# A graph network and its mixture-of-experts routing, laid into one unrolled pass over the groups

## What was changed

The two stages become one loop over 16 + 5 passes, unrolled on TensorE, VectorE, ScalarE and GpSimd (before, the first stage was a loop of the engine, two groups a turn). In pass `g` the first stage works on group `g`; routing normalises and transposes group `g-2`, computes the hidden layer of `g-3` (its last chunk one pass later), the logits, the choice and the places of `g-4`, and scatters `g-5`. Each piece of routing is put behind a certain tile `t` of the first stage. PSUM is divided anew: bank 0 holds adjacency transposes and aggregates in turn, bank 6 the output of the first stage (before: banks 6 and 7 in turn), bank 1 every hidden chunk (before: banks 5 and 6 in turn), bank 7 the transposed rows, the logits and the ranks in turn. WORK grows by 512 words and keeps the routing tensors apart from those of the first stage. The weights of routing, prepared at the end of the first stage before, are prepared at the end of pass 1.

```diff
+LAG = 5
 # TensorE
             def a_transpose(g):
-                reached(pe, A["adj_lo"], g.n)
+                reached(pe, A["agg_lo"], g.n)
             def a_aggregate(g):
-                    dst = PS[:, 1, t * P:(t + 1) * P]
+                    dst = PS[:, 0, t * P:(t + 1) * P]
+            def b_transpose(g):
+                pe.wait_ge(B["xn"], g.n + 1)
+                reached(pe, B["pos"], g.n - 1)
+                four_transposes(7, lambda t: XN3[:, bass.ds(g.n * PER + t, 1), :].rearrange("p a b -> p (a b)"), B["xT"])
+            def b_hidden(g, c):
+                pe.wait_ge(B["xT_lo"], g.n + 1)
+                reached(pe, B["gelu"], g.n * CH + c)
+                s = slice(c * P, (c + 1) * P)
+                product(PS[:, 1, :], (FW1[0][:, s], FW1[1][:, s]), (B_XH, B_XL)).then_inc(B["h"], 1)
+            def b_logits(g):
+                pe.wait_ge(B["gelu"], g.n * CH + CH)
+                if g.plus(1).live():
+                    pe.wait_ge(B["xT_lo"], g.n + 2)
+                reached(pe, B["pos"], g.n)
...
+            def b_rank(g):
+                pe.wait_ge(B["onehot"], g.n + 2)
...
             def a_body(g):
                 for t in range(PER):
+                    if t == 0 and g.plus(-4).live():
+                        b_hidden(g.plus(-4), CH - 1)
+                    if t == 1 and g.plus(-4).live():
+                        b_logits(g.plus(-4))
+                    if t > 0 and g.plus(-3).live():
+                        b_hidden(g.plus(-3), t - 1)
                     if t == 2 and up.live():
                         a_aggregate(up)
...
-                            reached(pe, A["x1"], g3.n - 1)
-                        dst = PS[:, 6 + g3.parity, t3 * D:(t3 + 1) * D]
+                            reached(pe, A["x1"], g3.n)
+                        dst = PS[:, 6, t3 * D:(t3 + 1) * D]
...
+                    if t == 2 and g.plus(-4).live():
+                        b_rank(g.plus(-4))
+                    if t == 3 and g.plus(-2).live():
+                        b_transpose(g.plus(-2))
+                if g.n == 1:
+                    late_transposes()
+                    pe.wait_ge(prep_done, 5)
-            over_groups(pe, a_body, 2, 1)
-            for n in range(GROUPS):
-                b_body(Group(0, n))
+            for n in range(GROUPS + LAG):
+                a_body(Group(0, n))
 # VectorE, in a_body
+                    if t == 3 and g.plus(-1).live():
+                        a_out(g.plus(-1))
...
-                    if t == 3 and g.plus(-1).live():
-                        a_out(g.plus(-1))
+                    if t == 0 and g.plus(-2).live():
+                        b_stats(g.plus(-2))
+                    if t == 0 and g.plus(-3).live():
+                        b_xlo(g.plus(-3))
+                    if t == 1 and g.plus(-4).live():
+                        b_pick(g.plus(-4))
+                    if t == 2 and g.plus(-2).live():
+                        ln_shift("B", g.n - 1, B)
+                    if t == 3 and g.plus(-4).live():
+                        b_place(g.plus(-4))
+                if g.n == 1:
                     late_lo()
+                    late_rows_lo()
 # ScalarE, in a_body
+                    if t == 2 and g.plus(-2).live():
+                        b_norm(g.plus(-2))
+                    if t == 0 and g.plus(-4).live():
+                        b_gelu(g.plus(-4), CH - 1)
+                    if t > 0 and g.plus(-3).live():
+                        b_gelu(g.plus(-3), t - 1)
+                    if t == 0 and g.plus(-3).live():
+                        b_x_hi(g.plus(-3))
+                if g.n == 1:
                     late_hi()
+                    late_rows_hi()
+                    act.wait_ge(prep_done, 4)
 # GpSimd, in a_body
+                    if t == 1 and g.plus(-2).live():
+                        ln_power(g.plus(-2), "B", B)
...
+                    if g.plus(-LAG).live():
+                        b_scatter(g.plus(-LAG), t)
```

More of the change, by code:

```diff
@@ L27 @@
 LO_ROW = 32
-WORK_WORDS = 11520
+WORK_WORDS = 12032
+LAG = 5
 SCALE = 64.0
@@ L210, in build @@
         S_EB = late.take(FF + D)
+        b = Carve(WORK[:, :])
+        NORM = {"B": dict(st=b.take(PER, 6), mv=b.take(PER, 2), ve=b.take(PER), rs=b.take(PER), nb=b.take(PER))}
+        B_XH = b.take(WIDE, dt=F16)
+        B_XL = b.take(WIDE, dt=F16)
+        rows_at = b.at
+        B_H = b.take(CH, WIDE)
+        LOGITS = b.take(TILES, EXPERTS)
+        LOGIT_MAX = b.take(PER, 1)
+        FIRST = b.take(PER, 1)
+        MARK = b.take(PER, EXPERTS)
+        PLACE = b.take(PER, EXPERTS)
+        ONEHOT = [b.take(PER + 1, EXPERTS, dt=F16) for _ in range(2)]
+        PLACES = b.take(TILES)
+        ZERO = b.take(D)
+        AFTER_B = b.at
+        late_rows = Carve(WORK[:, rows_at:])
+        n_late = D + EXPERTS * D
+        S_ROWB = late_rows.take(n_late)[0:2, :]
+        M_ROWB = late_rows.take(n_late, dt=F16)[0:2, :]
         WORK_A = WORK_WORDS - 3 * WIDE
@@ L238, in build @@
         A_JUNK = [a2.take(HID, dt=F16) for _ in range(2)]
-        rows = Carve(WORK[:, hidden_at:])
+        rows = Carve(WORK[:, AFTER_B + hidden_at:])
         S_ROWA = rows.take(ROWS_A)[0:2, :]
@@ L243, in build @@
         EPSI = rows.take(P)
[L244 to L259, removed]
+        assert AFTER_B + a2.at <= WORK_A
+        b = Carve(WORK[:, AFTER_B:])
         T_COUNT, T_BLOCKS, T_MASK = b.take(EXPERTS), b.take(EXPERTS), b.take(EXPERTS)
@@ L265, in build @@
         T_DIAG = b.take(2, P)
-        PLACES = b.take(TILES)
         T_MOVE = b.take(EXPERTS)
@@ L269, in build @@
         T_PLACE = b.take(TILES)
-        ZERO = b.take(D)
         PROB_MAX = b.take(TILES, 1)
@@ L428, in late_weights @@
                     sp.dma_start(dst, src).then_inc(w_late, 16)
-                for name, src in (("nb", nb_in), ("bd", bd_in.rearrange("e d -> (e d)"))):
-                    at = row_at[name] - ROWS_A
-                    sp.dma_start(S_ROWB[:, at:at + ROWS[name]], src.partition_broadcast(2)).then_inc(w_late, 16)
+                for at, n, src in ((0, D, nb_in), (D, EXPERTS * D, bd_in.rearrange("e d -> (e d)"))):
+                    sp.dma_start(S_ROWB[:, at:at + n], src.partition_broadcast(2)).then_inc(w_late, 16)
                 for c in range(CH):
@@ L576, in a_deg, with b_scatter @@
                 nc.gpsimd.tensor_tensor(DIS[:, bass.ds(g.n * PER, PER)], DEG[:, bass.ds(g.n * PER, PER)], NEGH[:, 0:PER], ALU.pow).then_inc(A["dis"], 1)
+            def b_scatter(g, t):
+                pool.wait_ge(B["pos"], g.n + 1)
+                n = g.tile(t)
+                nc.gpsimd.indirect_dma_start(out=ROWS_IN[:, :], out_offset=bass.IndirectOffsetOnAxis(ap=POS[:, n:n + 1], axis=0),
+                                             in_=XN3[:, n, :], in_offset=None).then_inc(scattered, 16)
             def a_body(g):
@@ L604, in _ @@
             a_rstd(Group(0, 1))
[L605 to L615, removed]
-            for n in range(GROUPS):
-                if n + 3 < GROUPS:
-                    ln_power(Group(0, n + 3), "B", B)
-                b_scatter(Group(0, n))
+            for n in range(GROUPS + LAG):
+                a_body(Group(0, n))
             def c_gather(g):
@@ L717, in agg_hi, with ln_normalise, tile_of, b_norm @@
                 reached(act, A["h"], g.tile(-4))
-                nc.scalar.activation(A_GH[g.parity], PS[:, 1, :], ACT.Copy).then_inc(A["agg_hi"], 1)
+                nc.scalar.activation(A_GH[g.parity], PS[:, 0, :], ACT.Copy).then_inc(A["agg_hi"], 1)
+            def ln_normalise(dst, src, k, at, sems):
+                act.wait_ge(sems["nb"], at)
+                for t in range(PER):
+                    last = nc.scalar.activation(dst(t), src(t), ACT.Identity, bias=NORM[k]["nb"][:, t:t + 1], scale=NORM[k]["rs"][:, t:t + 1])
+                last.then_inc(sems["xn"], 1)
+            def tile_of(tensor, g):
+                return lambda t: tensor[:, bass.ds(g.n * PER + t, 1), :].rearrange("p a b -> p (a b)")
+            def b_norm(g):
+                act.wait_ge(piece_lo, g.n + 1)
+                ln_normalise(tile_of(XN3, g), tile_of(X, g), "B", g.n + 1, B)
+            def b_x_hi(g):
+                act.wait_ge(B["xT"], g.n + 1)
+                reached(act, B["h"], g.n * CH)
+                nc.scalar.activation(B_XH, PS[:, 7, :], ACT.Copy).then_inc(B["xT_hi"], 1)
+            def b_gelu(g, c):
+                act.wait_ge(B["h"], g.n * CH + c + 1)
+                reached(act, B["logits"], g.n)
+                nc.scalar.activation(B_H[:, c], PS[:, 1, :], ACT.Gelu, bias=FB1[:, c:c + 1], scale=UNSCALE).then_inc(B["gelu"], 1)
             def a_body(g):
@@ L930, in late_lo @@
                 dve.wait_ge(transposed, 1)
-                nc.vector.tensor_copy(FB1[:], PS[:, 0, D:D + CH]).then_inc(prep_done, 1)
+                nc.vector.tensor_copy(FB1[:], PS[:, 7, D:D + CH]).then_inc(prep_done, 1)
             def late_rows_lo():
                 dve.wait_ge(prep_hi, 5)
```

(133 more changed lines are left out.)

73 lines of the change are left out of this document (6 added, 67 removed).

## The computation

```python
def _L0_gnn_ref(x, adjacency, epsilon, W1, b1, rms_weight, W2, b2):
    neighbor_sum = jnp.einsum('bnm,bmd->bnd', adjacency, x)
    agg = epsilon * x + neighbor_sum
    h = jnp.einsum('bnd,dh->bnh', agg, W1) + b1          # 128 -> 512
    h = jax.nn.silu(_rmsnorm(h, rms_weight))
    return jnp.einsum('bnh,hd->bnd', h, W2) + b2         # 512 -> 128

def _L0_ffn_ref(x, W1, b1, Wg, bg, Wd, bd):
    H = jax.nn.gelu(xf @ W1 + b1, approximate=False)     # 128 -> 512
    probs = jax.nn.softmax((H @ Wg + bg) / TEMP, axis=-1)   # 8 experts
    assign = jnp.argmax(probs, axis=-1)
    for e in range(Wd.shape[0]):
        y = H @ Wd[e] + bd[e]
        sel = (assign == e)[:, None]
        out = out + jnp.where(sel, probs[:, e:e + 1] * y, 0.0)
...
x = x + _L0_gnn_ref(_layernorm(x, axis=-1), adj, ...)
x = x + _L0_ffn_ref(_layernorm(x, axis=-1), ...)
x = x + _L1_gnn_ref(_layernorm(x, axis=-1), adj, ...)
x = x + _L1_ffn_ref(_layernorm(x, axis=-1), ...)
```

## Baseline

| what | before |
|---|---|
| time, median of 3 runs | 982.56 us |
| time of the profiled execution | 978.12 us |
| its span | 976.0 us, 25377 instructions |
| its mean granted clock of TensorE | 0.817 |
| PE busy | 760.9 us (78%) |
| DVE busy | 576.0 us (59%) |
| ACT busy | 517.6 us (53%) |
| POOL busy | 380.2 us (39%) |

### Profiler output for the unedited kernel

How to read it: one execution, slowest core, us unless ns; L and a number is a source line. 1 busy time by engine, 2 the same in 40 slices (tenths; PEclk the granted TensorE clock), 3 DMA queues, 4 the chain that set the end, 5 groups by cost and what they waited for, 6 DMA issues and landing times. The chain is left out here.

```text
span 976.0 us, 25377 instructions
## 1 busy us (share of the span) xinstructions
PE 760.9 (78%) x8231; PEld 571.4 (59%) x8231; DVE 576.0 (59%) x1894; ACT 517.6 (53%) x1075; POOL 380.2 (39%) x408
## 2 busy tenths in 40 slices
PE   2899999994998998579999625655557498878882
PEld 1566666662675766436666414544446388878882
DVE  4788888875243343446555346666665466676662
ACT  2677777776345445167877424444445245445452
POOL 4566666641245445400000075545431014444444
PEclk9999999996578678579999955555555599999997
DMA  3811111000000000146766511100000377788881
GB/s 95 213 34 32 32 32 32 16 2 22 11 23 33 22 22 33 54 154 220 253 230 228 180 41 28 28 22 22 22 11 1 130 274 285 287 306 306 300 308 50
DMA packets 99695, 107.18 MB, mean 110 GB/s; under 512 B 18444, under 2 KB 63412, under 8 KB 99640
## 3 DMA queue, kind: packets, MB, share of 16 engines
q1 hardware_dynamic: 94576, 97.28, 29.3%
q0 software_dynamic: 4096, 8.40, 2.9%
q10 hardware_dynamic: 968, 0.79, 0.3%
HBM read 20.71 MB, written 14.16 MB: 36 GB/s over the span
## 5 line engine op out<-in xcount | busy, mean ns | idle before, releaser
L553 POOL TENSOR_TENSOR WORK<-WORK,NEGH 128x4 f32<-128x4 f32 (+1 forms) x144 | 115.9, 808 | 297.6 <-DVE WORK L955 221.2
L625 POOL DMA_INDIRECT WORK<-rows_out,POS x64 | 61.7, 963 | 164.6 <-DMA rows_out<-XN 147.1
L762 ACT ACTIVATE WORK<-X,WORK 128x128 f32 (+1 forms) x128 | 51.3, 480 | 80.2 <-DVE WORK L971 80.2
L895 ACT ACTIVATE PS<-PS 128x512 f32<-128x512 f32 x64 | 37.8, 590 | 89.9 <-PE PS L1403 89.9
L1186 DVE TENSOR_TENSOR XN<-XN 128x512 f16<-128x512 f32 x72 | 49.8, 692 | 55.5 <-ACT XN L816 55.5
L1503 PE MATMUL PS<-SLOT,WORK 128*128 128x8 f32 x512 | 78.6, 295 | 3.7 <-ACT WORK L779 3.7
L1503 PEld LDWEIGHTS PS<-SLOT,WORK 128*128 128x128 f32 x512 | 77.2, 242 | 5.3 <-ACT WORK L779 5.3
L1401 PE MATMUL PS<-WORK,FW1H 128*128 128x512 f16 x136 | 63.5, 467 | 17.3 <-ACT WORK L779 8.3
L611 POOL DMA_INDIRECT rows_in<-XN,POS x64 | 62.4, 975 | 27.2 <-issue 17.2
L1600 PE MATMUL PS<-BROW,ONE 2*128 2x128 f16 x64 | 18.1, 283 | 69.7 <-DVE WORK L1227 69.7
L1653 PE MATMUL PS<-CHOSEN,EBIAS 128*128 (+1 forms) x192 | 42.9, 279 | 32.5 <-DMA WEXP<-WEXP 25.3
(11 more groups left out here) (291 smaller groups left out, 2797.2 us busy)
## 6 DMA issues: line engine op xcount, KB each, us to landing
WEXP<-WEXP SPq DMA_DIRECT2D x96, 256.0 KB, 2.4
WORK<-WEXP SPq DMA_DIRECT2D x72, 288.0 KB, 2.5
WORK<-WEXP SPq DMA_DIRECT2D x48, 256.0 KB, 2.4
SLOT<-WEXP SPq DMA_DIRECT2D x48, 256.0 KB, 2.5
XN<-rows_in SPq DMA_DIRECT2D x72, 64.0 KB, 1.8
rows_out<-XN SPq DMA_DIRECT2D x18, 256.0 KB, 2.9
X<-x SPq DMA_DIRECT2D x16, 256.0 KB, 2.8
out<-WORK SPq DMA_DIRECT2D x16, 256.0 KB, 2.5
```

The source lines that it names most:

```text
L553: nc.gpsimd.tensor_tensor(dst, src, NEGH[:, 0:k], ALU.pow).then_inc(s_out, 1)
L625: nc.gpsimd.indirect_dma_start(out=C_Y[g.parity][:, t], out_offset=None, in_=ROWS_OUT[:, :], in_offset=bass.IndirectOffsetOnAxis(ap=POS[:, ...
L762: last = nc.scalar.activation(dst(t), src(t), ACT.Identity, bias=NORM[k]["nb"][:, t:t + 1], scale=NORM[k]["rs"][:, t:t + 1])
```

## A guess before measuring

TensorE was taken to bound both stages. Start 25, 16 x 19.1 = 306, stop 5, low clock 24 and tail 22 us put routing's end at 382 instead of near 405, saving about 23: 960 us, range 936 to 985.

## Timing with the edit

Slower: a run takes 36.9% more time than it did.

The changed kernel takes 1343.22 us (median of 4 runs, 1340.99 to 1345.21) against 982.01 us before (4 runs, 979.95 to 986.19): a ratio of 1.369, 95% interval 1.365 to 1.373. It is 361 us slower.

A forecast was written before the change was run, and what follows sets the result against it.

The forecast's parts named there:

- the predicted 21.1: Merged loop: the length in us expected for each of twelve full passes, low clock included.
- ScalarE has 9.41 + 4.8 = 14.2 us a group and stays under TensorE's 19.1.: Merged pass: ScalarE's first-stage 9.41 and routing 4.8 us a group stay under TensorE's 12.04 + 7.1 = 19.1.
- A pass lasts as long as its busiest engine.: Merged loop: TensorE's work, 19.1 us a group, was taken as the pass's base length, 16 x 19.1 = 306 us.
- The other side would be 995 us: singly used banks and a fixed order, 24 us a pass.: Rival for twelve full passes: waits and low clock make each 24 us, 35 us more; slower by over 1%, chance 0.15.
- The low clock costs 2 us a group.: After each of twelve logits blocks: 2 us, 24 us together, somewhat under the 2.6 read for a block.
- TensorE's 19.1 us a group, 5 us for the late weights and 50 us for the last four groups.: Merged loop: 16 x 19.1 = 306 us; second-pass stop about 5; last four groups serially about 50, 22 more than 4 x 7.1.
- The idle stretch between the stages: Between the stages before: 25 us with TensorE busy 5.59 and 8.81 of 12.5, which the change was to take away.
- 382 in the sum: End of routing in the changed kernel: 382 us instead of near 405, about 23 us saved.

## Looking back

### Why the prediction was wrong

The prediction was 960 us, faster by 23; the kernel took 1343.22 us. **The cause is a ring between TensorE and ScalarE that the interleaving closed, with two table loads in each of its turns, and it shows as passes of 49.4 us against the predicted 21.1.** In a pass, TensorE is busy for 31.2 us at a mean granted clock of 0.67, which is about 21 us at the full clock and 10 us more for the low one, and it stands for 18 us, 12.4 of them before hidden chunks that wait for GELU and 5.2 before the logits. The prediction had 19.1 us of work, 2 for the clock and nothing for waiting.

Three things make up the ring's length: the table switches between SiLU and GELU (taken away by computing SiLU in the place of GELU, which is another function), GELU's place behind SiLU in ScalarE's step (moved to right behind the square sum), and bank 7, which routing's transposed rows, logits and ranks use in turn (logits and ranks moved to bank 5). Each was taken away by itself and with the others:

| what is taken away | time, us |
|---|---|
| nothing (the change) | 1343.22 |
| bank 7 in turn | 1307.06 |
| GELU behind SiLU | 1218.07 |
| table switches | 1153.79 |
| switches and GELU's place | 1119.84 |
| switches and bank 7 | 1103.97 |
| GELU's place and bank 7 | 1092.71 |
| all three | 987.46 |
| (the kernel before) | 981 to 986 |

With all three gone, 356 of the 361 us are gone, and the 1 to 6 us that are left are no more than the kernel before varies from run to run. For bank 7, GELU's place and the switches, in this order, each part alone gives 36, 125 and 189 us; each as the last one gives 132, 117 and 105. What a part gives depends on which others are still there, so no single number belongs to one.

- *ScalarE has 9.41 + 4.8 = 14.2 us a group and stays under TensorE's 19.1.* **This is the step that failed first.** Busy times of two stages were added, and what their mixing creates was left out. SiLU and GELU need different tables. Apart they cost one load each; in turn, tile by tile, they cost eight loads a pass, 8 x 1.283 = 10.3 us, and ScalarE has 24.5 us, more than TensorE's 19.1. Without the switches the kernel took 1153.79 us. The price stood in the profile before: a load for SiLU and one for GELU, 1283 ns each. The Trainium skill, page "ScalarE: Activation LUTs", section "Table sets: the hidden batching unit", says to group calls by table set and not by function; the 104 loads here, where one for each stage had been enough, agree. The same page of the Trainium skill, section "What ACT_TABLE_LOAD costs", gives about 1283 ns for the load, which this trace has to the digit, and a drain of about 1380 ns besides, which it has not: SiLU began at 424.52 us for 0.63 us, the load of GELU's table at 425.16 us for 1.28 us, and GELU at 426.46 us.
- *A pass lasts as long as its busiest engine.* This failed about as heavily. With one bank for the hidden chunks, TensorE waits each time for GELU, which ScalarE issued last in the step, behind a copy that needs TensorE's own transposes, behind SiLU and behind both loads. With GELU moved forward alone the kernel took 1218.07 us. Without the switches and with bank 7 relieved, but with GELU in its old place, it still took 1103.97 us against 987.46 with GELU moved forward.
- *The other side would be 995 us: singly used banks and a fixed order, 24 us a pass.* The mechanism was named and its size was not worked out: the pass is 49.4 us. Following one step round its semaphores would have shown load, SiLU, load and GELU in a row ahead of each hidden chunk, 3.93 us as measured, four times a pass.
- *The low clock costs 2 us a group.* In the changed kernel it cost about 10 us a pass. This follows from the ring: with the three parts gone and nothing else done for it, the granted clock rose from 0.67 to 0.85, and TensorE was busy 96.59 us of 100. Even there the term was too small: 96.59 x 0.85 is 18.8 us of work in a pass of 22.9, which leaves about 3.3 us for the low clock. The 2 us went by 29 of a group's 32 logits matmuls, those in the stretch of the trace that was read; the whole block at 316.85 us of the kernel before took 6.97 us against 3.74 at the full clock, 3.2 more and not 2.6. What lowers the clock in the freed kernel is open: with three quarters of the logits left out it was still 0.88 and 0.85 in two stretches of 100 us, but then TensorE had new waits of about 3.3 us a pass.
- *TensorE's 19.1 us a group, 5 us for the late weights and 50 us for the last four groups.* These terms were nearly right: in the kernel with the three parts gone TensorE's work is 18.8 us a pass, it stood 4.5 us where the late weights are prepared, and the last four groups took 55.5 us. They show that there was little to win: even freed, the pass is 22.9 us, where the two stages took 12.5 + 9.7 = 22.2 us a group before. The idle stretch between the stages, which the change does remove, is given back by the longer pass, the stop and the tail: routing's last places are written at 416 us, against 406.5 before and 382 in the sum.

No version with the full arithmetic beat the kernel before. The nearest are the stages laid apart again with the logits and ranks in bank 5, 1033.6 us (one run), and, with the stages interleaved, SiLU computed from tanh, which shares GELU's table, with GELU moved forward and bank 5: 1039.49 us, ratio 1.062.

### What to carry to other kernels

Before two stages are interleaved, list the functions that ScalarE computes in each: here two of them needed different tables, every change from one to the other added a load of 1.28 us, and the sum of the two busy times was no bound. Then follow each buffer that exists once around its ring, in the order in which the engines issue, and add up the ring; the busy shares did not show it, since no engine was busy for even two thirds of a pass. Put the operation that frees the only buffer first in its engine's step, not last: here that alone was worth 125 us.

### What the runs showed of the hardware

- A table load can cost more or less than its 1.28 us. Taken out of the changed kernel, 103 loads gave back 189 us, 1.8 us each: they lay in the ring, and without them TensorE's granted clock was 0.77 in place of 0.67. With the ring loosened (GELU ahead of SiLU, logits and ranks in a bank of their own) 105 of them gave back 105 us, 1.0 us each.
- Tanh and GELU share a table: in the kernel with both in turn, tile by tile, there was one load for GELU and none for tanh.
- TensorE's low clock can outlast the short matmuls. In the kernel with SiLU from tanh, 32 fp32 matmuls of 8 columns took 4.17 us; in the 5 us behind them the granted clock was 0.50, the lower of the two levels, and dense matmuls of 512 columns took 0.59 to 0.63 us each, against 0.38 at 268.00 us.

```profile
258.03 4.17 PE L1438 MATMUL PS<-SLOT,WORK 128*128 128x8 f32 x32
262.05 0.59 PE L1384 MATMUL PS<-WORK,FW1H 128*128 128x512 f16 x1
262.43 0.63 PE L1385 MATMUL PS<-WORK,FW1H 128*128 128x512 f16 x1
...
268.00 0.38 PE L1385 MATMUL PS<-WORK,FW1H 128*128 128x512 f16 x1
```
